# Splitting the last block's z3 into two half-width passes in a recommender kernel

## The edit

It acts on the last block alone. Of z3's 39 matmuls of 128 samples it makes 78 of 64 samples: 14 for the first 64 samples ahead of the last tile's `layer2`, the other 25 behind it, and then 39 for the second 64 samples. The z2 part of h1 is issued behind z3, ahead of the wait for z3 in SBUF. h1 goes to two PSUM banks and h2 to two more, each with a count of its own, so that ScalarE can take one while TensorE fills the other. The final product takes h2 half by half.

```diff
+HALF_B = BLOCK_B // 2
+TAIL_J = 14
...
+            def tail_h1():
+                for c in range(C1):
+                    act.wait_ge(tail_h1_full, c // 2 + 1)
+                    nc.scalar.activation(h1[:, c, :], p_u[c // 2][:, c % 2 * BLOCK_B:(c % 2 + 1) * BLOCK_B], ACT.Relu,
+                                         bias=bt1[c]).then_inc(tail_h1_made, 1)
+
+            def tail_h2():
+                for c in range(C2):
+                    act.wait_ge(tail_h2_full, c + 1)
+                    nc.scalar.activation(h2[:, c, :], p_u[2 + c][:, 0:BLOCK_B], ACT.Relu,
+                                         bias=bt2[c]).then_inc(tail_h2_made, 1)
...
             tower_z(n)
-            tower_h1(n, p_u[0])
-            tower_h2(n)
+            tail_h1()
+            tail_h2()
             tower_y(n)
...
+            def tail_z3(b0, b1, j0, j1):
+
+                if j0 == 0:
+                    pe.wait_ge(g_kept, TILES_BLOCK * (BLOCKS - 1) + b1 // TILE_B)
+                for j in range(j0, j1):
+                    last = nc.tensor.matmul(p_tower[:, b0:b1], w2[:, j, :], g_all[:, j, b0:b1],
+                                            start=(j == 0 and b0 == 0), stop=(j == F - 1 and b1 == BLOCK_B))
+                if b1 == BLOCK_B and j1 == F:
+                    last.then_inc(z3_full, 1)
+
+            def tail_1(part, z):
+
+                for c in range(C1):
+                    o, h = p_u[c // 2][:, c % 2 * BLOCK_B:(c % 2 + 1) * BLOCK_B], slice(c * 128, (c + 1) * 128)
+                    last = nc.tensor.matmul(o, wt1c[:, h] if part is None else wt1[:, part, h], z,
+                                            start=(part == 0 and c % 2 == 0), stop=(part == 2 and c % 2 == 1))
+                    if part == 2 and c % 2 == 1:
+                        last.then_inc(tail_h1_full, 1)
+
+            def tail_2():
+                for i in range(C1):
+                    pe.wait_ge(tail_h1_made, i + 1)
+                    for c in range(C2):
+                        last = nc.tensor.matmul(p_u[2 + c][:, 0:BLOCK_B], wt2[:, i, c * 128:(c + 1) * 128],
+                                                h1[:, i, :], start=(i == 0), stop=(i == C1 - 1))
+                        if i == C1 - 1:
+                            last.then_inc(tail_h2_full, 1)
+
+            def tail_3():
+                for i in range(C2):
+                    pe.wait_ge(tail_h2_made, i + 1)
                     last = nc.tensor.matmul(p_tower[0:1, 0:BLOCK_B], wt3[i], h2[:, i, :], start=(i == 0), stop=(i == C2 - 1))
                 last.then_inc(y_full, 1)
...
             T = TILES_BLOCK * BLOCKS - 1
             pair = MACROS * BLOCKS // 2 - 1
             layer2(T - 1, TILES_BLOCK - 2, pair, 1)
-            bank_free(T + 1, 0)
-            tower_1_early(n, p_u[0])
+            for q in range(2 + C2):
+                bank_free(T + 1, q)
+            pe.wait_ge(z1_made, MACROS * BLOCKS)
+            z_ctx = ctxt[:, bass.ds(BLOCK_B * n, BLOCK_B)]
+            tail_1(0, z1[:, bass.ds(BLOCK_B * n, BLOCK_B)])
+            tail_1(None, z_ctx)
+            tail_z3(0, HALF_B, 0, TAIL_J)
             layer2(T, TILES_BLOCK - 1, pair, 1)
-            tower_z3(n, 0, F)
-            tower_1_late(n, p_u[0])
-            tower_2(n)
-            tower_3(n)
+            tail_z3(0, HALF_B, TAIL_J, F)
+            tail_z3(HALF_B, BLOCK_B, 0, F)
+            pe.wait_ge(z3_made, 2 * n + 1)
+            tail_1(1, z2[:])
+            pe.wait_ge(z3_made, 2 * n + 2)
+            tail_1(2, z3[:])
+            tail_2()
+            tail_3()
 
 
 # ---- launch: one core; the host only lays the arrays out ----
```

More of the change, by code:

```diff
@@ L229, in build @@
         y_made = sem("y_made")
+        tail_h1_full = sem("tail_h1_full")
+        tail_h1_made = sem("tail_h1_made")
+        tail_h2_full = sem("tail_h2_full")
+        tail_h2_made = sem("tail_h2_made")
         stored = sem("stored")
@@ L863, in tower_3 @@
                 last.then_inc(y_full, 1)
+            def tail_z3(b0, b1, j0, j1):
[24 more added lines that the diff above has]
+                    pe.wait_ge(tail_h2_made, i + 1)
+                    last = nc.tensor.matmul(p_tower[0:1, 0:BLOCK_B], wt3[i], h2[:, i, :], start=(i == 0), stop=(i == C2 - 1))
+                last.then_inc(y_full, 1)
             def prepare(M, par, s):
```

## The computation

```python
def _cin_layer(X0, Xi, W, b):            # B=512, F0=39, D=16, H=128
    Wr = W.reshape(H, F0_, Fi)
    return jnp.einsum('hjk,bjd,bkd->bhd', Wr, X0, Xi) + b[None, :, None]
...
for W, b in Ws:                          # three layers
    Xi = _cin_layer(X0, Xi, W, b)
    res.append(Xi.sum(axis=2))           # z1, z2, z3, each 512 x 128
...
h = jnp.concatenate([z, dense_ctx], axis=1)
h = jnp.maximum(h @ W_top1 + b_top1, 0.0)    # 512 wide
h = jnp.maximum(h @ W_top2 + b_top2, 0.0)    # 256 wide
y = h @ W_top3
```

## Where the time went without the edit

| | |
|---|---|
| time, median of 3 runs | 664.83 us (664.4 to 669.16) |
| the profiled execution's own time | 665.26 us |
| its span | 663.2 us, granted TensorE clock 0.992 |
| TensorE matmul (PE) busy | 649.0 us, 98% of the span |
| TensorE weight loads (PEld) busy | 518.5 us, 78% |
| VectorE, ScalarE, GpSimd busy | 558.8, 442.2, 466.6 us |
| chain of waits | PE 94%, z3 (L827) 5% of it |
| last slice of 40 (16.6 us) | PE 7 tenths, PEld 7, ScalarE 1, clock 9 |

### Profiler output for the unedited kernel

The page is one execution under the profiler, slowest core; times in us unless marked ns, Lnnn a source line. Parts: engine busy times, 40 slices in busy tenths (PEclk is TensorE's granted clock), DMA queues, the critical chain, the costliest instruction groups (busy, mean ns, idle before and its releaser), DMA issues.

```text
span 663.2 us, 11303 instructions
## 1 busy us (share of the span) xinstructions
PE 649.0 (98%) x3070; PEld 518.5 (78%) x3070; DVE 558.8 (84%) x1558; ACT 442.2 (67%) x1449; POOL 466.6 (70%) x376
## 2 busy tenths in 40 slices
PE   7998999999999999999999999999999999999997
PEld 7786678777788777777778877778778887777877
DVE  4669999999984799999995699999997589999970
ACT  3554677687753777777773677877785477778761
POOL 6888788888873688888875478787876367444540
PEclk8799999999999999999999999999999999999999
DMA  6123564140403004040311301313040300400000
GB/s 216 15 54 98 135 231 129 20 120 8 127 11 114 16 8 126 7 119 19 92 46 44 91 5 47 90 27 110 18 121 16 106 17 8 125 3 5 1 1 1
DMA packets 38357, 42.25 MB, mean 64 GB/s; under 512 B 17824, under 2 KB 22549, under 8 KB 38166
## 3 DMA queue, kind: packets, MB, share of 16 engines
q1 hardware_dynamic: 32661, 40.23, 20.0%
q0 software_dynamic: 5632, 1.31, 2.5%
HBM read 8.84 MB, written 0.00 MB: 13 GB/s over the span
## 4 chain that ended last, share of the span: by engine, by line
PE 94%; DVE 2%; DMA 2%; ACT 1%; issue 1%; POOL 1%; SPq 0%; POOLq 0%; DVEq 0%
PE p_u L804 22%; PE p_u L806 22%; PE p_u L805 22%; PE p_x L779 6%; PE p_tower L827 5%; PE p_g L818 5%; PE p_x L774 2%; PE p_x L773 2%; PE p_x L776 2%; PE p_tower L854 1%; DVE z L595 1%; DMA g_all<-w_in 1%; PE p_x L744 1%; PE p_x L756 1%; PE p_tower L840 0%
## 5 line engine op out<-in xcount | busy, mean ns | idle before, releaser
L457 ACT ACTIVATE prod<-p_u,x0t 128x128 f32<-128x128 f32 x1024 | 290.4, 375 | 103.5 <-PE p_u L806 103.3
L636 DVE SCALAR_TENSOR_TENSOR parts<-p_u,x0t,parts 128x128 f32<-128x128 f32 x1024 | 283.6, 341 | 41.9 <-PE p_u L806 41.7
L804 PE MATMUL p_u<-w1h,x1h 128*128 128x512 f32 (+1 forms) x640 | 288.5, 451 | 0.8 <-ACT x1h L438 0.8
L806 PE MATMUL p_u<-w1h,x1l 128*128 128x512 f32 (+1 forms) x640 | 250.4, 391 | 0.0
L805 PE MATMUL p_u<-w1l,x1h 128*128 128x512 f32 (+1 forms) x640 | 250.1, 391 | 0.0
L335 POOL DMA_INDIRECT emb<-table_in,idx_all x176 | 205.1, 1165 | 49.9 <-issue 47.8
L354 POOL TENSOR_TENSOR parts<-parts,prod 128x512 f32<-128x512 f32 x128 | 176.9, 1382 | 53.0 <-ACT prod L457 39.7
L804 PEld LDWEIGHTS p_u<-w1h,x1h 128*128 128x128 f32 x640 | 120.9, 189 | 37.8 <-issue 8.2
L805 PEld LDWEIGHTS p_u<-w1l,x1h 128*128 128x128 f32 x640 | 121.5, 190 | 35.6 <-issue 10.8
L806 PEld LDWEIGHTS p_u<-w1h,x1l 128*128 128x128 f32 x640 | 120.7, 189 | 26.1
L349 POOL TENSOR_TENSOR parts<-prod 128x512 f32<-128x512 f32 x64 | 83.5, 1304 | 73.2 <-ACT prod L457 72.4
(11 more groups left out here) (86 smaller groups left out, 387.3 us busy)
## 6 DMA issues: line engine op xcount, KB each, us to landing
fac_b<-xx SPq DMA_DIRECT2D x90, 234.0 KB
fac_a<-xx SPq DMA_DIRECT2D x45, 78.0 KB
emb<-table_in,idx_all POOLq DMA_INDIRECT x176, 4.0
g_all<-w_in SPq DMA_DIRECT2D x3, 832.0 KB, 6.2
w<-w_in SPq DMA_DIRECT2D x1, 2496.0 KB, 9.6
xx<-xx SPq DMA_DIRECT2D x30, 78.0 KB
fac_b<-xx SPq DMA_DIRECT2D x15, 156.0 KB
bd<-x0t SPq DMA_DIRECT2D x120, 10.0 KB
```

Source lines behind the costliest of these rows:

```text
L457: last = nc.scalar.activation(dst[:, i * H:(i + 1) * H], u[:, i * H:(i + 1) * H], ACT.Copy, scale=x0t[:, par, t, j:j + 1])
L636: nc.vector.scalar_tensor_tensor(out=chain[i][:, p], in0=u[:, i * H:(i + 1) * H], scalar=x0t[:, par, t, j:j + 1], in1=add, op0=ALU.mult, o ...
L804: nc.tensor.matmul(u, xh, wh, start=True, stop=False)
L806: nc.tensor.matmul(u, xl, wh, start=False, stop=True).then_inc(u_full, 1)
```

## A guess before measuring

The prediction took the tail as one chain of TensorE and ScalarE, with weight loads setting the cost of half matmuls: 7.1 us lost up to z3's end, 1.7 us gained behind, net 5.4 us slower, 670.2 us, range 667.3 to 672.0.

## Measured

Slower: a run takes 0.71% more time than it did.

| | before | after |
|---|---|---|
| time, median of 10 runs | 665.3 us (664.4 to 669.16) | 670.54 us (669.34 to 672.38) |
| ratio | | 1.0071, 95% interval 1.0052 to 1.0091 |
| the profiled execution's own time | 665.26 us | 670.08 us |
| its span, granted clock | 663.2 us, 0.992 | 668.4 us, 0.992 |

The kernel is 0.7% slower. The page's first row for the kernel after shows more TensorE work: 78 more instructions than the 3070 of before, PE busy up from 649.0 to 656.8 us, PEld from 518.5 to 526.7 us.

The account below looks back on a forecast made before the run.

Parts of the forecast that it names:

- The step on the load: Last block's z3: each instruction still loads 128 weight columns, 110 ns, so a half-width matmul costs 0.23 us like a whole one.
- The sum ahead of z3's end: Tail up to z3's last matmul: last product starts 2.1 us later, z3 ends at 662.1 against 655.0, 7.1 us lost.
- The gains behind z3: Tail after z3: z2 part covers a wait (0.6 us), h1 evacuation overlaps (0.55), h2 and y overlap (0.5); 1.7 us gained.
- The other side: z3 in the tail: if loads keep up, a half matmul takes 0.12 us, z3 ends near 653.7, kernel takes 661.8 us.
- The net: Whole kernel: 7.1 us lost up to z3's end less 1.7 us gained behind it, 5.4 us slower, 0.8%.

## Looking back

### Why the prediction was right

**The main cause.** The change doubles the number of z3 instructions of the last block, from 78 to 156, and an instruction of 64 samples costs as much as one of 128: 0.111 us against 0.113. z3's instructions so take 17.5 us of TensorE instead of 9.0. Of the 8.5 us more, 1.8 fall into time around the last tile's product (`layer2`) in which it was held up before, 1.5 of them recorded as idle. The z1 part of h1 starts 0.36 us later, and z3 ends 7.04 us later than before, counted from the start of the last tile but one's product. The parts behind z3 give 1.55 us back, and the measured outcome is 670.54 us against 665.3, ratio 1.0071 (1.0052 to 1.0091).

**Why a half costs a whole.** Each instruction loads 128 weight columns for itself, and the longer of load and stream decides. Four points, all fp32 with a contraction over 128 rows and at a granted clock of 1.00, show both sides:

| weight columns | samples | start to start | record of the load |
|---|---|---|---|
| 128 | 128 | 0.113 us | 192 ns |
| 128 | 64 | 0.111 us | 192 ns |
| 64 | 128 | 0.110 us | 137 ns |
| 64 | 64 | 0.059 us | 138 ns |

Halving one of the two saves next to nothing; halving both halves the time. With half the weight columns in the changed kernel (half of z3's outputs left out) it took 663.0 us. The rows written to PSUM were halved with them; what points at the load is its record, shorter by 54 ns where the instruction became cheaper by 52. The Trainium skill, page "TensorE: Matmul & The Clock Gate", section "LDWEIGHTS (loading the stationary operand)", says that a load takes time by its columns, not its rows, at columns / 1.2 in ns. By that page 128 columns would take an estimated 107 ns and 64 columns 53. The traces agree with the difference, as the record shrinks by 54 ns for 64 columns less; the records as a whole are some 85 ns longer than the estimates, and no run here varied the rows.

**The step on the load.** The prediction took a half matmul (two instructions) to cost as much as a whole one, since the records of two loads, 192 ns for 128 columns and 82 ns for one, leave 110 ns for the columns. That held: 0.111 us for an instruction. The half matmul was put at 0.23 us and came out at 0.222.

**The sum ahead of z3's end.** It was put at 7.1 us and measured 7.04, and that it is so close is luck, as two small errors cancel. The change makes the z1 part wait for four free banks, where one was enough before. The sum put this at nothing; the z1 part starts 0.90 us behind the start of the last tile but one's product instead of 0.54, and the last product starts 2.36 us later, not 2.1. Against that the 64 halves behind it took 14.4 us from the first start to the last end, not the 14.7 of the sum. With none of the 14 halves issued ahead of the product it started on time, and z3 still ended 0.84 us later than with 14 ahead, so the held-back product wasn't the loss.

**The gains behind z3.** They were put at 1.7 us and measured 1.55. From z3's end to the end of h1's matmuls 2.51 us became 1.84 (0.67 saved, 0.6 foreseen: the z2 part now runs while ScalarE moves z3). From there to h2's first matmul 0.46 us became 0.01 (0.45, for 0.55). From h2's first matmul to y 3.67 us became 3.24 (0.43, for 0.5). With z3 put back whole and these parts kept, the kernel took 663.64 us against 664.96, ratio 0.9972 (0.9955 to 0.9989), and its tail, from the start of the last tile but one's product to y, was 1.62 us shorter: together they are a gain by themselves. No run took one of them alone; their shares are read from the two traces.

**The other side.** The strongest way to a faster kernel was that a half matmul costs some 0.12 us, with 661.8 us as its price, 3 us less than before. With half the weight columns a half matmul did cost 0.117 us (two instructions of 0.059), and the tail was 2.15 us shorter than before, the median 2.0. So the direction held and the gain was put about 1 us too high: z3 ended 0.74 us earlier, not 1.3 (the forecast's own steps add up to 653.5 us for z3's end where it wrote 653.7), and 1.41 us came back behind it, not 1.7. Even with halves at half the price, the split itself would bring only 0.5 us beyond what the parts behind z3 bring (18.27 against 18.80 us of tail).

**The net.** 5.4 us were forecast, on the 664.83 us then known, which made 670.2; the tails differ by 5.49 us and the medians of 10 runs by 5.2.

### What to carry to other kernels

Before splitting a matmul along its moving side, compare the stream of the piece with the load of its weights: with 128 fp32 weight columns a piece of 64 moving columns costs as much as one of 128 here (other widths weren't tried), so a split in two doubles the time on TensorE and pays only for what it moves into idle time, 1.8 us of 8.5 in this case. What did pay, by 1.6 us together, was work whose inputs are ready placed behind z3's end, and more than one bank for each layer of the tower, so that evacuation and matmuls overlap. Compare tails from an event that the change leaves alone, not from the span's start.

### What the runs showed of the hardware that was not expected

At 128 weight columns and 128 samples the fp32 matmul instruction is balanced: it goes from start to start in 0.113 us, and halving the samples alone (0.111) or the weight columns alone (0.110) brings no more than 0.003 us, while halving both brings it to 0.059.

The granted clock of TensorE rose from 0.50 to 1.00 (from 1.2 to 2.4 GHz) at 23.3 us in the profiled execution of the kernel before and at 31.6 us in that of the kernel with z3 whole, though both have the same program up to the tail. The same early group of matmuls starts 3.8 us later in the latter, and that execution took 667.76 us where its kernel's median is 663.64. In both TensorE was at work without a recorded pause from 18.2 and 18.4 us until the clock rose, after waits of 2.8 and 1.4 us. What decides the moment wasn't tried.
